# Attention and quantized FFN layer: row minima of negated scores in place of row maxima, and two VectorE jobs at other places of the step

**Profile.** The page is one execution under the profiler, slowest core; times in us unless marked ns, Lnnn a source line. Parts: engine busy times, 40 slices in busy tenths (PEclk is TensorE's granted clock), DMA queues, the critical chain, the costliest instruction groups (busy, mean ns, idle before and its releaser), DMA issues.

```text
span 1615.7 us, 25790 instructions
## 1 busy us (share of the span) xinstructions
PE 1568.5 (97%) x7792; PEld 1318.3 (82%) x7792; DVE 1196.3 (74%) x2787; ACT 1003.6 (62%) x2952; POOL 943.0 (58%) x982
## 2 busy tenths in 40 slices
PE   8998999999999999999999999999999999999997
PEld 6877788888888888878888888887888888888886
DVE  5534788888777888877888787787877777776636
ACT  5435777777766777767777767675545545554222
POOL 2545787877776787767877787674133333343212
PEclk9999999999999999999999999999999999999999
DMA  8787556555646555765555554564144241433202
GB/s 297 283 286 245 166 163 178 163 171 155 188 147 198 176 185 161 222 195 178 164 156 175 175 170 150 147 197 140 37 157 137 85 157 62 155 122 103 98 1 105
DMA packets 173738, 260.52 MB, mean 161 GB/s; under 512 B 15520, under 2 KB 132384, under 8 KB 173472
## 3 DMA queue, kind: packets, MB, share of 16 engines
q1 hardware_dynamic: 173600, 258.86, 50.7%
HBM read 169.67 MB, written 89.13 MB: 160 GB/s over the span
## 4 chain that ended last, share of the span: by engine, by line
PE 80%; DVE 9%; POOL 3%; ACT 3%; issue 3%; DMA 1%; SPq 0%; DVEq 0%; ACTq 0%; POOLq 0%
PE ps L815 19%; PE ps L676 19%; PE ps L737 16%; PE ps L834 9%; PE ps L654 5%; PE ps L724 4%; PE ps L691 4%; PE ps L711 2%; DVE pair_value_mid L1180 2%; PE ps L693 1%; DVE probs L1195 1%; DVE pt_parts L1107 1%; ACT pair_value_mid L929 1%; POOL q_parts L1418 1%; DVE probs L1190 1%
## 5 line engine op out<-in xcount | busy, mean ns | idle before, releaser
L676 PE MATMUL ps<-xc,wc 128*128 128x512 f32 x1680 | 439.1, 398 | 16.8 <-DVE c_sb L1110 10.3
L737 PE MATMUL ps<-wo_parts,o_parts 128*128 128x512 f32 x1536 | 374.5, 393 | 9.2 <-issue 9.2
L676 PEld LDWEIGHTS ps<-xc,wc 128*128 128x128 f32 x1680 | 305.5, 189 | 81.9 <-issue 21.4
L737 PEld LDWEIGHTS ps<-wo_parts,o_parts 128*128 128x128 f32 x1536 | 287.4, 189 | 74.4 <-issue 13.4
L815 PE MATMUL ps<-x_parts,ffn_w 128*128 128x512 f32 x1344 | 309.6, 389 | 0.0
L815 PEld LDWEIGHTS ps<-x_parts,ffn_w 128*128 128x128 f32 x1344 | 252.1, 188 | 52.3
L960 ACT ACTIVATE probs<-probs,neg_max 128x128 f32<-128x128 f32 x512 | 198.8, 392 | 110.2 <-DVE neg_max L1200 110.2
L1418 POOL TENSOR_TENSOR q_parts<-qk_raw,q_parts 128x512 fp32r<-128x512 f32 x128 | 176.1, 1381 | 17.4 <-ACT q_parts L845 16.8
L1418 POOL TENSOR_TENSOR pair_value_late<-pair_value_late,absmax_sb_late 128x256 f32<-128x256 f32 x49 | 36.2, 738 | 254.8 <-DVE pair_value_late L1180 254.8
L1110 DVE TENSOR_TENSOR acc<-ps,acc 128x512 f32<-128x512 f32 x240 | 157.5, 680 | 35.3 <-PE ps L737 32.4
L1418 POOL TENSOR_TENSOR wo_parts<-wo_raw,wo_parts 128x512 fp32r<-128x512 f32 x60 | 88.5, 1474 | 144.1 <-ACT wo_parts L845 144.1
(11 more groups left out here) (87 smaller groups left out, 2729.5 us busy)
## 6 DMA issues: line engine op xcount, KB each, us to landing
qk_scr<-c_sb SPq DMA_DIRECT2D x160, 256.0 KB, 3.3
qk_raw<-qk_scr SPq DMA_DIRECT2D x64, 640.0 KB, 4.4
v_parts<-v_scr SPq DMA_DIRECT2D x192, 128.0 KB, 2.8
ffn_w<-ffn_parts SPq DMA_DIRECT2D x21, 1024.0 KB, 8.4
w_raw<-w_units SPq DMA_DIRECT2D x40, 512.0 KB, 5.1
v_scr<-v_stage SPq DMA_DIRECT2D x32, 512.0 KB, 3.9
wo_raw<-w_o SPq DMA_DIRECT2D x60, 256.0 KB, 3.7
ffn_parts<-w_split_late SPq DMA_DIRECT2D x49, 256.0 KB, 2.8
```

What stands on the lines that cost most here:

```text
L676: mm = nc.tensor.matmul(to, wc[:, slot, s, k, :], xc[:, slot, m, k, :], start=(slot in (0, 1, 3) and k == 0 and n == 0), stop=(k == 1 and ...
L737: mm = nc.tensor.matmul(Y, o_half(n, tt)[:, s, h, :], wo_parts[:, (HQ * gq + h) % WO_RING, m, :], start=(h == 0 and k == 0), stop=(h == HQ ...
```

**Starting point.**

- median of 3 runs: 1616.68 us (1615.89 to 1616.68)
- profiled execution, its own time: 1617.52 us
- its span in the profile: 1615.7 us
- PE busy: 1568.5 us (97%)
- PEld busy: 1318.3 us (82%)
- DVE busy: 1196.3 us (74%)
- ACT busy: 1003.6 us (62%)
- POOL busy: 943.0 us (58%)
- chain that ended last, by engine: PE 80%, DVE 9%, POOL 3%, ACT 3%, issue 3%, DMA 1%

**Reference program.**

```python
s = einsum('bhgnd,bhmd->bhgnm', q, k) / sqrt(128)   # q, k, v are x times wq, wk, wv
s = where((j <= i) & (i - j < 64), s, -inf)
p = softmax(s)                                      # row maximum, exp, row sum, division
x = layernorm(x + (p @ v) @ wo.T)                   # first layernorm: "the first tokens' statistics" below
Wg, Wu, Wd = (NF4_CODE[q] * absmax for each block of 64)   # 4-bit codes
x = layernorm(x + (silu(x @ Wg.T) * (x @ Wu.T)) @ Wd.T)
```

**Change tried.** Three edits. The row pass writes minus SCALE times the masked score and keeps the row's minimum, which is the bias that the exponential needs; the small multiplication that made the bias out of the row maximum, and its semaphore, go away, and the exponential's scale becomes -1. `take_bits` for a chunk is issued by VectorE in the middle of the step that uses it, ahead of `split_context`, and no longer at the end of the step before in the sequence of chunks (or, for chunk 0, in the phase ahead of the steps). `batch_stats` of the first half of the tokens stands at the same place, one step later, ahead of `take_bits`; that of the second half stays at the step's end.

```diff
-        row_max, neg_max = sb("row_max", [P, 2, NB]), sb("neg_max", [P, 2, NB])
+        neg_max = sb("neg_max", [P, 2, NB])
...
             def exps(n, c):
-                act.wait_ge(neg_max_ready, 2 * n + c + 1)
+                act.wait_ge(max_found, 2 * n + c + 1)
                 for j in range(NB):
                     at_ = probs[n % 2][:, c, j * P:(j + 1) * P]
-                    e = nc.scalar.activation(at_, at_, ACT.Exp, bias=neg_max[:, c, j:j + 1], scale=SCALE,
+                    e = nc.scalar.activation(at_, at_, ACT.Exp, bias=neg_max[:, c, j:j + 1], scale=-1.0,
...
-                    m = nc.vector.tensor_tensor_reduce(out=tile, in0=score[:, j, 0, :], in1=tile, scale=1.0,
-                                                       scalar=-3.4e38, op0=ALU.add, op1=ALU.max,
-                                                       accum_out=row_max[:, c, j:j + 1])
+                    m = nc.vector.tensor_tensor_reduce(out=tile, in0=score[:, j, 0, :], in1=tile, scale=-SCALE,
+                                                       scalar=3.4e38, op0=ALU.add, op1=ALU.min,
+                                                       accum_out=neg_max[:, c, j:j + 1])
                 m.then_inc(max_found, 1)
-                dve.wait_ge(max_found, 2 * n + c + 1)
-                nc.vector.tensor_scalar(neg_max[:, c, :], row_max[:, c, :], -SCALE, None, ALU.mult).then_inc(neg_max_ready, 1)
...
-                if j == TT - 2:
-                    take_bits(0)
...
                     invert_sum(n, 1)
                 if busy(n):
+                    if 0 <= n - 3 and (n - 3) // BPT == G - 1:
+                        batch_stats(n - 3)
+                    if n in MID_STEPS:
+                        take_bits(MID_CHUNK[n])
                     if 0 <= n - 1:
                         split_context(n - 1, range(2))
...
                     placed(4)
-                    if n in MID_STEPS and MID_CHUNK[n] + 1 < MID:
-                        take_bits(MID_CHUNK[n] + 1)
...
-                if 0 <= n - 2 and (n - 2) // BPT % G == G - 1:
+                if (n - 2) // BPT == 2 * G - 1:
                     batch_stats(n - 2)
```

More of the change, by code:

```diff
@@ L262, in decoder_layer @@
         qk_hi, qk_lo = sem("qk_hi"), sem("qk_lo")
-        scores_done, masked, max_found, neg_max_ready = (
-            sem("scores_done"), sem("masked"), sem("max_found"), sem("neg_max_ready"))
+        scores_done, masked, max_found = sem("scores_done"), sem("masked"), sem("max_found")
         exp_done, inv_ready, probs_ready = sem("exp_done"), sem("inv_ready"), sem("probs_ready")
```

**Predicted.** The prediction took TensorE to bound the attention steps. A third of its 12.7 us of VectorE waits, 4 us, plus one clock dip of 1.75 us gave about 5.7 us less: 1611.0 us, range 1604 to 1617.5 us.

**Outcome.** Faster: a run takes 1.1% less time than it did.

The changed kernel took 1596.88 us (median of 4 runs, 1593.36 to 1601.21) against 1616.29 us (1614.09 to 1616.68): ratio 0.9887, 95% interval 0.9866 to 0.9907, 19.4 us less. The span of the profiled execution fell from 1615.7 to 1594.7 us, by 21.0 us.

A forecast was written before the change was run, and what follows sets the result against it.

The forecast's parts named there:

- this mechanism: Where VectorE runs late, bits and statistics delay what TensorE awaits after the merge; moving both shortens that chain about 2.2 us.
- the ceiling of the sum: Of 12.7 us of TensorE's waits for VectorE about a third, 4 us, goes, plus one clock dip of 1.75 us.
- The clock dip: Long TensorE waits come with a granted clock of 0.93 over 25 us; one such dip, 1.75 us, is spared.
- The step with statistics: In the step shown, bits and statistics exceed 0.98 us of VectorE idle time; 1.2 us come back, net about 1 us.
- worth nothing by itself: 128 small multiplications at 0.17 us, about 22 us of VectorE, lie almost all beside a busy TensorE and gain nothing.
- The way to slower: Bits ahead of context's low parts and value pairs delay ScalarE: 35 chunks at 0.2 us, 1624 us; slower: 0.09.

**Why the prediction had the direction right and the size wrong.**

Forecast was 1611.0 us, 5.7 us less, with a range down to 1604 us; the change took 19.4 us (1616.29 to 1596.88 us).

**The main cause** is where the bit masks stand in VectorE's queue. At the end of the step they followed the merge (three predicated copies, about 4 us), when VectorE was already late, and TensorE awaited what came behind them (the low parts of the probabilities, the row pass, and the additions into `c_sb` that empty a PSUM bank). Bits and statistics moved without the row pass gave ratio 0.9885 against 0.9887 for everything; the bits alone gave 14.4 us. Making the bits a second time cost 22.8 us at the old place and about 2 us at the new one, for some 40 us of VectorE's time either way. The prediction had this mechanism, and the statistics' part in it.

**The failed step: the ceiling of the sum.** The prediction's sum took TensorE's waits that name a VectorE line, 12.7 us, as all there was to gain beside a clock dip of 1.75 us, and then only a third of them, 4 us.

- The share was too small. Two thirds of these waits went, 8.4 us: those for `c_sb` fell from 10.3 to 3.0 us, those for the row pass from 2.4 to 1.3 us.
- TensorE's waits ahead of the output projection, whose releaser the profile calls only "issue", were left out. They fell from 9.2 to 6.2 us; with the bits made twice at the old place they rose to 12.0 us, so a part of them too follows a late VectorE.
- A wait costs more than its idle time. One product's six matmuls take 1.53 us and each 0.39 us, so by estimate they start every (1.53 - 0.39) / 5 = 0.23 us and overlap by 0.16 us, which every interruption loses. The trace lists 36 waits of TensorE before and 17 after, which makes 3 us.

In the profiled executions TensorE's idle time (span less busy) fell from 47.2 to 35.8 us, by 11.4 us, and the lost overlap gives 3 us. Three stretches of 25 us at a granted clock of 0.93, which is partly the lower of the two levels, 1.2 GHz, are gone as well, each worth 7% of 25 us, 1.75 us, together 5.2 us. That is 19.6 of the 21.0 us; the rest, 1.4 us, isn't accounted for.

**The clock dip** was sized about right, and the further two are luck of the two executions as far as the runs show. One stood behind the wait of 2.75 us that the change removed. A second stood behind a wait of 1.83 us; with the bits alone moved a wait of 1.68 us at the same place had none behind it. The third stood behind a wait of 2.05 us that the changed kernel still has, 2.13 us, without a dip. Nor does a long wait always bring one: with the bits alone moved, the wait of 2.75 us was still 2.31 us and the clock stayed at 1.00. Over whole runs the mean granted clock was 0.9943 in 16 runs of the kernel before (0.991 to 0.996) and 0.9955 in 4 of the changed one (0.993 to 0.998): by estimate some 2 us of full-speed work and not 5.2.

**The step with statistics.** Forecast was that in the one step shown from the kernel before, bits and statistics in the middle, 2.2 us against 0.98 us of idle time, would give back 1.2 us and net 1 us. That step (step 34) fell from 21.2 to 16.4 us: the whole wait of 2.75 us went, and the dip behind it. The context's low parts did come without idle time ahead of them, but the trace after lists no wait of TensorE between 660 and 693 us, so neither they nor what follows the merge came too late. Slack was read from one engine's idle time alone, not from when the consumer needs the output.

**The multiplication was mis-sized.** The small multiplication that the row pass no longer needs was put at 0.17 us, 22 us in all, and "worth nothing by itself". In the kernel before it kept VectorE 42.3 us, and the bits took 963 ns in the mean, 572 ns after:

```profile
L1200 DVE TENSOR_SCALAR neg_max<-row_max 128x4 f32<-128x4 f32 x128 | 42.3, 331 | 4.4
...
L1166 DVE TENSOR_TENSOR code_bits_mid<-code_u_mid,bit_of 128x256 int32<-128x256 int32 x35 | 33.7, 963 | 0.0
```

```profile
L1165 DVE TENSOR_TENSOR code_bits_mid<-code_u_mid,bit_of 128x256 int32<-128x256 int32 x35 | 20.0, 572 | 0.0
```

Taken away alone, it made the kernel 11.0 us faster. Beside the moves it adds 1.4 us by the medians (1598.28 to 1596.88 us) and nothing by the ratios (0.9885 and 0.9887). Both shorten the same chain, and with the moves most steps already take the common 15.1 or 16.45 us. So "worth nothing by itself" came out nearly true beside the moves and false without them.

**The way to slower** (bits ahead of ScalarE's value pairs hold these up, 1624 us) was refuted: twice the bits at that place still gave 1599.13 us.

**What to carry to other kernels.**

When the bounding engine is 97% busy, measure the length of repeated steps and look for those that exceed the common one: the excess is the prize, and here, at 19.3 us, it was half as much again as the waits that named VectorE. A helper engine with spare time can still be late once per step; take work out of the queue between its longest job and the next result that is awaited, and put it where it waits for another engine. Two edits that shorten the same late chain are not to be added up.

**What the runs showed that was not expected.**

A small operation of VectorE between SBUF tiles lasted until GpSimd's running one ended. In the kernel before (timeline of both engines):

```profile
337.11 0.73 POOL L1418 TENSOR_TENSOR w_tmp<-w_raw 128x256 f32<-128x256 f32 x1 [0.17 <-POOL wc L1418]
337.19 0.68 DVE L1200 TENSOR_SCALAR neg_max<-row_max 128x4 f32<-128x4 f32 x1
```

The multiplication of 128x4 values, 0.17 us undisturbed, took 0.68 us and ended at 337.87 us, 0.03 us after GpSimd's operation. The longest took 1.27 us. Of the 128 multiplications 62 took over 0.2 us, and each of these ended 0.02 to 0.03 us after an operation of GpSimd; of the 35 bit operations 26 took 0.89 to 1.52 us, and each ended 0.28 us after one. The Trainium skill, SBUF — State Buffer, section "SBUF: two separate sides", says that VectorE and GpSimd share one pair of SBUF ports as an exclusive lock, where a VectorE operation runs in a two-port mode or has two SBUF inputs (these only against a GpSimd operation that reads SBUF), and that whichever starts first holds it for its whole instruction while the other blocks; these rows agree, though no run shows in which mode the multiplication ran. So the price of these small operations on VectorE was set by what GpSimd ran at that place, which fits the bits' getting shorter when they were moved (963 to 572 ns).

TensorE's busy share said little: 97% before, 98% after, for 1.1% of time. The Trainium skill, Trainium Kernel Development and Optimization, section "Performance Expectations", calls matmul busy time a bad metric for how close a kernel is to roofline, because matmuls are pipelined; the trace agrees in part: 9.6 us of the gain lie inside "busy" time (1568.5 to 1558.9 us), of which the lost overlap is 3 us by the estimate above and the clock 5.2 us.

Whether the granted clock falls was not fixed by the kernel's text. The wait of some 2.1 us ahead of one of the last output projections is in the kernel before, in the changed one and in the four with single parts of the change. A dip followed it in the traces of the kernel before (at 1127 us), of both moves and of the statistics alone, and none in those of the changed kernel, of the row pass alone and of the bits alone.
